# Moving a rounding from VectorE to GpSimd, and a bias from ScalarE to VectorE, in an integer attention

**Trace summary.** The page is one execution under the profiler, slowest core; times in us unless marked ns, Lnnn a source line. Parts: engine busy times, 40 slices in busy tenths (PEclk is TensorE's granted clock), DMA queues, the critical chain, the costliest instruction groups (busy, mean ns, idle before and its releaser), DMA issues. The chain is left out here.

```text
span 1927.1 us, 25949 instructions
## 1 busy us (share of the span) xinstructions
PE 1516.3 (79%) x8417; PEld 922.5 (48%) x8419; DVE 1169.8 (61%) x2270; ACT 838.7 (44%) x1645; POOL 553.9 (29%) x578
## 2 busy tenths in 40 slices
PE   6899879987259677777899988999898977999800
PEld 4656635555133122246444445335465556888700
DVE  3537742245657899988999994443366452444343
ACT  2237521122635565625999992210364232333300
POOL 0100100212110899944000001111301415555375
PEclk9999979998579899998555557999899978999955
DMA  2010000010100000001333340000000008999832
GB/s 86 27 45 2 2 22 0 26 57 1 50 30 0 0 1 0 1 1 79 61 72 73 73 76 33 1 1 0 1 2 3 14 22 261 341 344 342 280 106 84
DMA packets 117813, 126.19 MB, mean 65 GB/s; under 512 B 75088, under 2 KB 93648, under 8 KB 116272
## 3 DMA queue, kind: packets, MB, share of 16 engines
q1 hardware_dynamic: 108512, 99.48, 16.9%
q0 software_dynamic: 9168, 25.05, 4.0%
HBM read 88.97 MB, written 18.74 MB: 56 GB/s over the span
## 5 line engine op out<-in xcount | busy, mean ns | idle before, releaser
L446 POOL TENSOR_TENSOR rstd<-var,minus_half 128x1 f32<-128x1 f32 x96 | 61.2, 637 | 729.0 <-DVE var L430 729.0
L1715 POOL TENSOR_TENSOR l_drive<-l_area,l_xpad 128x512 f32<-128x512 f32 x128 | 158.5, 1271 | 67.4 <-ACT l_xpad L1733 67.4
L1689 PE MATMUL psum<-l_drive,consts 128*128 128x512 f32 x256 | 135.7, 633 | 38.0 <-DVE l_drive L1780 37.8
L2112 ACT ACTIVATE l2x_rings<-psum,l2x_mx,l2x_q_s 128x1024 f32<-128x1024 f32 x128 | 154.2, 1205 | 7.9 <-DVE l2x_mx L2083 5.8
L2587 POOL DMA_INDIRECT l3f_rows<-moe_rows,l3f_token_ids x127 | 120.5, 949 | 125.2 <-PE psum L2614 91.5
L2069 DVE TENSOR_REDUCE l2x_mx<-psum 128x1 f32<-128x1024 f32 x128 | 155.1, 1213 | 0.9 <-PE psum L2035 0.9
L1774 DVE TENSOR_TENSOR_SCAN l_state<-psum,l_drive 128x512 f32<-128x512 f32 x128 | 152.0, 1207 | 4.5 <-ACT psum L1746 4.5
L2035 PE MATMUL psum<-l2x_kT,l2x_qT 48*128 48x512 bf16 x256 | 129.4, 610 | 13.9 <-ACT l2x_rings L2112 6.6
L2672 DVE COPY l3f_xT<-psum 128x256 f32<-128x256 f32 x127 | 53.9, 425 | 134.9 <-PE psum L2614 124.3
L2625 PE MATMUL psum<-l3f_xT,l3f_of_expert 128*96 128x128 f32 x1016 | 134.3, 276 | 0.0
L363 ACT ACTIVATE XT<-psum 128x256 f32<-128x256 f32 x88 | 33.8, 384 | 220.5 <-PE psum L398 220.5
(11 more groups left out here) (472 smaller groups left out, 3282.3 us busy)
## 6 DMA issues: line engine op xcount, KB each, us to landing
l3f_of_expert<-in_experts SPq DMA_DIRECT2D x127, 320.0 KB
moe_out<-l3f_y_out SPq DMA_DIRECT2D x127, 128.0 KB
arena<-in_pack SPq DMA_DIRECT2D x1, 3660.0 KB, 12.1
arena<-in_pack SPq DMA_DIRECT2D x1, 3277.0 KB, 10.6
arena<-in_pack SPq DMA_DIRECT2D x1, 2688.0 KB, 10.1
arena<-in_pack SPq DMA_DIRECT2D x1, 2303.0 KB, 9.0
l3f_rows<-moe_rows,l3f_token_ids POOLq DMA_INDIRECT x127
arena<-in_pack SPq DMA_DIRECT2D x1, 1538.0 KB, 6.7
```

The source lines that it names most:

```text
L1689: nc.tensor.matmul(sum_bank(c), k.identity[:, :], drive[:, (4 * i + c) % 8, :], start=n == 0, stop=n == states - 1, skip_group_check=True) ...
L1715: nc.gpsimd.tensor_tensor(drive[:, (4 * i + c) % 8, :], dx[:, c, half * HALF:(half + 1) * HALF], b_copy[:, i % 2, :], ALU.mult).then_inc(d ...
L2112: nc.scalar.activation(e[:, i % 3, :], score_banks(i).rearrange("p b t -> p (b t)"), ACT.Exp, bias=mx[:, i % 4, 1:2], scale=q_s[:, i:i + 1 ...
```

**Old kernel.**

| what | value |
|---|---|
| median of 3 runs (1927.11 to 1956.38) | 1931.21 us |
| profiled execution: its own time | 1928.88 us |
| profiled execution: span | 1927.1 us |
| granted TensorE clock, mean over the span | 0.842 |
| busy share of the span: PE, DVE, ACT, POOL | 79%, 61%, 44%, 29% |
| first to last exponential of the attention (128) | 917.9 to 1150.2 us |
| exponential, 128 x 1024, mean | 1205 ns |
| maximum, 128 x 1024, mean | 1213 ns |
| rounding, 128 x 1024, mean | 683 ns |
| bias on VectorE, mean | 204 ns |
| bias on ScalarE, mean | 294 ns |
| copy of a turned tile on ScalarE, mean | 1013 ns |

**Computes.**

```python
def _fq_sym(x, axis):        # also for v, along the tokens
    s = jnp.maximum(jnp.max(jnp.abs(x), axis=axis, keepdims=True) / 127.0, 1e-08)
    return jnp.clip(jnp.round(x / s), -127.0, 127.0) * s
def _fq_unsigned(x, axis):
    s = jnp.maximum(jnp.max(x, axis=axis, keepdims=True) / 255.0, 1e-08)
    return jnp.clip(jnp.round(x / s), 0.0, 255.0) * s
...
q, k, v = _fq_sym(q, axis=-1), _fq_sym(k, axis=-1), _fq_sym(v, axis=2)   # 16 heads of 16
attn = jnp.einsum('bhqd,bhkd->bhqk', q, k)          # 1024 queries x 1024 keys per head
attn = jax.nn.softmax(attn.astype(jnp.float32), axis=-1)
attn = _fq_unsigned(attn, axis=-1)
out = jnp.einsum('bhqk,bhkd->bhqd', attn, v)
```

**Change tried.** GpSimd rounds the exponentials of odd units, VectorE those of even units only; the counter of rounded units is split in two accordingly. VectorE computes the bias of every unit, and ScalarE none. The instruction that rounds has the same operands and types on both engines. GpSimd adds the bias into the residual after its roundings, where it did it at the block's start before.

```diff
+        def wait_for_free(eng, u):
+            if u >= 4 and by_dma(u):
+                wait_for_landed(eng, u - 4)
+            elif u >= 4:
+                eng.wait_ge(turned_, u // 2 - 1)
+
+        by_pool = lambda u: u % 2 == 1
+
+        def wait_for_rounded(eng, u):
+            eng.wait_ge(rounded_by_pool if by_pool(u) else rounded_by_dve, u // 2 + 1)
+
+        def round_off(eng, u):
+            return eng.tensor_scalar(whole[:, u % 4, :], e[:, u % 3, :], ROUND, -ROUND, ALU.add, ALU.add)
...
             def _(pool):
+                for u in range(1, units, 2):
+                    pool.wait_ge(exp, u + 1)
+                    wait_for_free(pool, u)
+                    round_off(nc.gpsimd, u).then_inc(rounded_by_pool, 1)
                 bias_into_residual(k, bp)
...
-                    if 2 <= i < units + 2:
+                    if 2 <= i < units + 2 and not by_pool(i - 2):
                         u = i - 2
                         dve.wait_ge(exp, u + 1)
-                        if u >= 4:
-                            if by_dma(u):
-                                wait_for_landed(dve, u - 4)
-                            else:
-                                dve.wait_ge(turned_, u // 2 - 1)
-                        nc.vector.tensor_scalar(whole[:, u % 4, :], e[:, u % 3, :], ROUND, -ROUND,
-                                                ALU.add, ALU.add).then_inc(rounded, 1)
-                    if i < units and not by_dma(i):
+                        wait_for_free(dve, u)
+                        round_off(nc.vector, u).then_inc(rounded_by_dve, 1)
+                    if i < units:
                         dve.wait_ge(max_taken, i + 1)
                         nc.vector.tensor_scalar(mx[:, i % 4, 1:2], mx[:, i % 4, 0:1], q_s[:, i:i + 1], LOG_255,
-                                                ALU.mult, ALU.add).then_inc(bias_by_dve, 1)
+                                                ALU.mult, ALU.add).then_inc(bias_ready, 1)
...
-                        if by_dma(i):
-                            act.wait_ge(max_taken, i + 1)
-                            nc.scalar.activation(mx[:, i % 4, 1:2], mx[:, i % 4, 0:1], ACT.Copy, bias=LOG_255,
-                                                 scale=q_s[:, i:i + 1]).then_inc(bias_by_act, 1)
-                            act.wait_ge(bias_by_act, i // 2 + 1)
-                        else:
-                            act.wait_ge(bias_by_dve, i // 2 + 1)
+                        act.wait_ge(bias_ready, i + 1)
                         if i >= 3:
-                            act.wait_ge(rounded, i - 2)
+                            wait_for_rounded(act, i - 3)
...
                 for u in range(1, units, 2):
-                    sp.wait_ge(rounded, u + 1)
+                    wait_for_rounded(sp, u)
```

More of the change, by code:

```diff
@@ L2009, in l2_xattn @@
         units, lag = TILES * heads, 7
-        names = ("scores", "max_taken", "bias_by_dve", "bias_by_act", "exp", "rounded", "turned", "turned_copied", "added", "row")
-        scores, max_taken, bias_by_dve, bias_by_act, exp, rounded, turned_, turned_copied, added, row_done = (
+        names = ("scores", "max_taken", "bias", "exp", "rounded_by_dve", "rounded_by_pool", "turned", "turned_copied",
+                 "added", "row")
+        (scores, max_taken, bias_ready, exp, rounded_by_dve, rounded_by_pool, turned_, turned_copied, added, row_done) = (
             k.sem("l2x_" + n) for n in names)
@@ L2040, in _ @@
                         u = i - 4
-                        pe.wait_ge(rounded, u + 1)
+                        wait_for_rounded(pe, u)
                         if u >= 2:
```

**Effect.** Change in run time: +0.96%.

The kernel with the change took 1951.12 us (median of 29 runs), the one before 1929.52 us (30 runs). The ratio is 1.0096, with a 95% interval of 1.0083 to 1.0110, so about 18.5 us were lost where 10 us were forecast as a gain. The profiled execution spans 1949.7 us.

What follows compares the result with a forecast made beforehand. Three full engines bound the layer 2 attention loop; TensorE, next limit at 3.45 us a pair, would cut 0.16 us from 3.61, over 64 pairs 10 us, giving 1920 us, 8 times in 10 between 1907 and 1937.

Steps and rivals of the forecast that it cites:

- What bounds the loop: Layer 2 attention loop: VectorE, ScalarE, TensorE all full; TensorE next limit at 3.45 us a pair, gaining 10 us.
- The cost of GpSimd's rounding: GpSimd, one rounding of 1024 elements a pair: estimated 2.5 us, from 0.3 us fixed plus a slope.
- the other side: Strongest way to slower: GpSimd's rounding takes 3.4 us or is held up by VectorE's; pair about 4.0 us, kernel 1955 us.
- It also fits where the two engines must take turns: GpSimd's 2.5 us rounding fits into 3.45 us a pair even where VectorE and GpSimd alternate at SBUF.
- The transposing DMA has several units of slack: DMA that transposes rounded tiles in the attention loop: has several units of slack.
- The step that the exponentials would not notice the longer rounding: Attention loop: the exponential three units later waits for the rounding, some 4 us later, so the delay is hidden.

**Why the prediction was wrong.**

The main cause of the loss is the time of one rounding on GpSimd. It was estimated at 2.5 us and takes 3.63 us alone and 4.05 us where it meets VectorE's rounding. With one a pair of units GpSimd became the limit: undisturbed it starts one every 3.60 us, which leaves next to nothing to gain in a loop that had taken 3.66 us a pair on average, and what holds GpSimd up comes on top. This is shown by replacing that instruction alone by a cast of the same tile, which takes 1.12 us: the kernel then takes 1918.5 us, 0.9943 times the time before, where the change has 1.0096.

- **What bounds the loop.** The prediction said that VectorE, ScalarE and TensorE are all full and that TensorE, at a clock of 0.50, would be the next limit at 3.45 us a pair, a gain of 10 us. This held where GpSimd allowed it: with the cast in place of the rounding TensorE was busy for 196 of 200 us at a clock of 0.50, the loop took 228.6 us instead of 238.9, and the kernel took 1918.5 us, against 1920 us predicted for the change. The two figures a pair were a little low, as the 3.61 us before, from which the 3.45 us was worked out, was that of one pair: on average a pair took 3.66 us before and 3.48 us with the cast, a fall of 0.18 us where 0.16 us was forecast.
- **The cost of GpSimd's rounding: the step that failed.** The estimate took a tensor_scalar of 256 columns at 0.85 us, subtracted 0.3 us as fixed (a tensor_scalar of two columns took 0.30 us on GpSimd in the trace before) and went on by the remaining slope. That instruction has one operation, a multiplication; the rounding has two additions. Less the same 0.3 us, 1024 columns in 3.62 us are 3.2 ns a column, against 2.1 ns in the estimate (0.55 us for 256). That the second operation makes the difference is argued, not tested; the types differ too (f32 to f32 there, f32 to bf16 here). The cast of 1024 columns, 1.04 us in the trace of the kernel before, was further still from 3.62 us. Four times the 0.85 us, 3.4 us, which the prediction kept for the other side, was nearer.
- **What one-input operations cost there.** The Trainium skill's page "GPSIMD Engine Reference", section "4.1 Engine selection", gives elementwise work to VectorE and calls one-input operations on GpSimd roughly line-rate. The cast, 1.04 us for 1024 columns, agrees; the rounding, 3.62 us, does not, and the measurement decides.
- **"It also fits where the two engines must take turns": failed with it.** When VectorE's rounding runs across the end of one of GpSimd's roundings, the first lasts 1.48 us instead of 0.68 and the next one on GpSimd 4.05 us instead of 3.63, and a pair takes 4.03 us. A rounding of 2.5 us would have left some 0.9 us a pair for this; one of 3.63 us leaves none. The Trainium skill's page "SBUF — State Buffer", section "SBUF: two separate sides", describes the port that the two share as an exclusive lock held for a whole instruction. The trace agrees that the two hold each other up, but not for a whole instruction, and the measurement decides: 34 of GpSimd's 64 roundings contain a whole rounding of VectorE, such as that of 943.61 to 944.29 us inside 941.92 to 945.54 us, and neither is longer than alone; only near the start and the end of GpSimd's are the records longer. With VectorE rounding only 128 of 1024 columns no rounding on GpSimd took more than 3.67 us.
- **"The transposing DMA has several units of slack": failed for GpSimd.** A single rounding of 3.6 us passes before a place is filled again. That is about half a microsecond more than the 3.0 us in which most of the DMAs landed; 12 of the 64 took 3.97 to 4.65 us, and GpSimd waited 8.7 us for them.
- **The step that the exponentials would not notice the longer rounding: failed too.** The exponential that needs a place of the ring of three waits for the rounding of three units ago, and these waits for GpSimd came to 15.1 us; with the cast there were none.
- **The price of each part.** From the first exponential to the projection the loop took 238.9 us before and 255.2 us after. The 255.2 us are: 2.8 us until the first odd exponential is done, 230.1 us for 64 roundings on GpSimd undisturbed (its busy time in a run with neither turns nor landing waits), 8.5 us by which turns lengthen them (238.6 - 230.1), 8.7 us of waits for landings, and 5.1 us from the last rounding to the projection. GpSimd's own 230.1 us take away nearly the whole gain: with the start and the end they make 238.0 us, against 238.9 us before and 228.6 us with the cast. Turns and landings, 17.2 us together, make the loss. Of the 22.6 us between the two profiled executions (1927.1 and 1949.7 us) the loop makes 16.3 us; most of the rest lies behind it, and its cause stays open. With four places for the rounded odd units (no landing waits) and VectorE rounding only 128 of 1024 columns of the even units (hardly any turns) the ratio to the kernel before is 1.0029; with the shortened rounding alone it is 1.0080; with the four places alone it is 1.0144, since then GpSimd and VectorE meet in nearly every pair, at 4.02 us.
- **The moved bias is not the cause.** With the rounding moved and the bias left on ScalarE the ratio is 1.0104, the same loss within the intervals, and the loop takes 254.4 us.
- **The other side.** The prediction gave a rounding of 3.4 us, pairs of 4.0 us and 1955 us as the strongest way to slower. That is the mechanism that came about, though only part of the pairs took 4.0 us: the average was 3.83 us, and the kernel took 1951 us. The wrong step was to take 2.5 us for the likelier figure although the rows at hand, 1.04 us for the cast and four times 0.85 us, lay more than three times apart.

**What to carry to other kernels.**

An engine that takes work over from full ones must be costed with the very instruction it gets: on GpSimd a cast, or a tensor_scalar with one operation, said little of the one with two. Where three engines are within 5% of full, the new engine must stay below what the loop needs per step with room for turns and landings, or the gain is gone. A wait that shows in a trace need not add to the time: the waits for landings, taken away, made the kernel slower, as the pauses had kept two engines from meeting in every pair.

**What was not expected of the hardware.**

A tensor_scalar with two additions takes 3.62 us on GpSimd for 128 x 1024 from f32 to bf16, and a cast of the same tile 1.04 to 1.24 us. VectorE does the rounding in 0.68 us. When VectorE's rounding runs across the end of one of GpSimd's, both records grow (1.48 and 4.05 us), but in the middle of GpSimd's neither does. With two more places for the rounded tiles the loop locked into the first of these phases and stayed there: 56 pairs in a row at 4.02 us.
